# Row rates loaded instead of multiplied out, the end of the mixer stage reordered, and a shorter preparation, in a decoder layer

## The chip, the cores and the metric

The kernel runs on one core of one Trainium2 chip. The metric is the device time of one execution in microseconds (us); a kernel's time is the median of its runs.

## What is computed

A decoder layer on x of 4 x 512 x 128 (f32), three stages, each followed by a residual sum and a layer norm: a recurrent mixer, cross attention to a context of 154 rows, and a mixture of 15 experts (top 3) beside a shared one. The change touches the mixer most. Its reference, cut:

```python
dt = jnp.clip(jax.nn.softplus(params[..., 0] + dt_bias), DT_MIN, DT_MAX)
kd = K_MAX * jax.nn.sigmoid(params[..., 1])
A = jnp.exp(A_log)
...
S = 1.0 / (1.0 + dt_t[..., None] * k_t[..., None] + (dt_t * dt_t)[..., None] * A)
z = S[..., None] * (z - dtE * A[None, :, :, None] * s + dtE * (Bz_t[..., None] * u_t[:, :, None, :]))
s = s + dtE * z + dtE * (Bx_t[..., None] * u_t[:, :, None, :])
y = jnp.einsum('bhn,bhnd->bhd', Cz_t, z) + jnp.einsum('bhn,bhnd->bhd', Cx_t, s)
```

over 512 steps, 32 heads and 32 states a head, followed by `(y + skip * value) * silu(gate)` and the product with W_out.

## The kernel before

**Units.** The 32 heads lie in 8 groups of 4 (g = 0 to 7, 128 partitions = 4 heads x 32 states), four groups to a unit (u = 0, 1). The 512 steps are cut into 16 chunks of 32; inside a chunk the recurrence is turned into matrix products, and 16 small states a unit are chained from chunk to chunk.

**Preparation, once.** From one projection of all rows VectorE works out dt and dt times k (`dt_steps`, L628 to L654). SyncE writes them to scratch in DRAM in 64-byte pieces, in the order the recurrence wants (`store_rows`, L538, 8 DMAs a call pair), and loads them back broadcast over the 32 states (`load_coef`, L454); ScalarE multiplies one of the two planes by -A (`scale_coef`). VectorE convolves the first batch row (`head_conv`) and runs the unit 0 recurrence for it (`next_unit(dve, L)`, 31 steps of two operations). SyncE writes the rows of the other batch rows meanwhile.

**Loop over the 4 batch rows**, two blocks with a barrier behind each. In the first block each engine runs a list written out by hand:

- TensorE: `rates()` (L729), 8 products of 64 rows of contraction, then 32 products `bc(i)` (L741, L742; 128 rows, weights loaded by SyncE two groups ahead at L703), whose drains by ScalarE are the ring of two banks `act_ring`. The rates products are first in that ring; ScalarE takes the logarithm of each into `winv` (L1027), loads another function's table (L1111) and only then drains `bc(0)` (L1033, L1043).
- VectorE: the unit 1 recurrence of the same batch row (`products()`) with running sums of the logarithms in it (L1241, they need the logarithms of a unit), then `inverse_norms(0)` (L1248), which waits for `norm_roots(0)` (L1099) of ScalarE and so for `bc(15)`, then the groups 0 to 7.
- The end of the block, after group 7: ScalarE `scale_coef(0)`, `spread(0,2)`, `drain_dx(7)` (L1063), `spread(0,3)` (L1075), `own_blocks(1)` (L1091); VectorE the chain of unit 1 (L1273 to L1280, 44 steps) which waits for `drain_dx(7)` and for all of `spread(0,*)`, then `skipped`, `gated`, part of the next batch row's recurrence and the sums into `xres` (L1423, L1429); TensorE two casts (L776), `outputs(0,*)` (L873 own values, L877 states), the four `u_blocks(1)` (L767), keys and values of the attention, `outputs(1,*)`, and `mix()` (L1006), one product with W_out for each half, in two banks.

The second block is attention and experts; VectorE goes on with the next recurrence in its gaps (`next_unit`).

## Time and profile before

| | us |
|---|---|
| median of 3 runs | 1350.62 (1345.52 to 1355.63) |
| the profiled execution | 1357.53 |
| its span, first to last instruction | 1355.9 |
| TensorE busy | 1057.9 (78% of the span) |
| VectorE busy | 952.9 (70%) |
| ScalarE busy | 547.9 (40%) |
| mean granted TensorE clock | 0.774 of 2.4 GHz |

Busy shares are averages over stages with different limits. PE is TensorE, PEld its weight loads, DVE VectorE, ACT ScalarE, POOL GpSimd, SP SyncE; a q behind a name is that engine's instruction queue. A product in f32 appears as two records. In brackets stands the idle time of an engine ahead of an instruction, and what ended it; "issue" is idle time that no wait in the profile explains.

### The profile page before, as it was taken

The page shows a single profiled execution, that of the slowest core. Times are in us where ns is not written, and L with a number is a line of the kernel's source. Part 1 is how long each engine was busy: PE and PEld are TensorE (multiplying, and loading weights), DVE is VectorE, ACT ScalarE, POOL GpSimd, SP SyncE. Part 2 cuts the span into 40 slices and gives each one's busy share as a digit, 9 for nine tenths or more (in the row PEclk, how much of TensorE's full clock was granted, in tenths as well). Part 3 has the DMA queues.
Part 4 walks back from the last instruction along what each step waited for, and adds up shares of the span by engine and source line. Part 5 has one row for each costly group of instructions (what it writes and reads, how often), then busy time and mean ns, then how long its engine had stood idle before and what let it go on. Part 6 is the DMA issues. An engine that isn't in the chain of part 4 may idle for free. (4 is left out here: it accounts for less than half of the span.)

```text
span 1355.9 us, 41168 instructions
## 1 busy us (share of the span) xinstructions
PE 1057.9 (78%) x17956; PEld 634.3 (47%) x17956; DVE 952.9 (70%) x2337; ACT 547.9 (40%) x1102; POOL 43.5 (3%) x93
## 2 busy tenths in 40 slices
PE   1069987866969997876888999786696999786687
PEld 0023554644633455554553356554463445564454
DVE  5665866866867746885787485785786774787568
ACT  2245542544325541435334544254432554243532
POOL 0000100002000100000200010000200010000020
PEclk7559985856978995665896898686696999677579
DMA  4632103005011113001301111200501101300230
GB/s 121 119 72 62 33 23 68 8 3 163 1 51 47 32 34 73 3 8 61 103 8 59 47 34 38 53 8 3 163 1 51 47 32 34 72 8 4 96 68 8
DMA packets 37955, 65.09 MB, mean 48 GB/s; under 512 B 19585, under 2 KB 27266, under 8 KB 34050
## 3 DMA queue, kind: packets, MB, share of 16 engines
q1 hardware_dynamic: 33538, 62.05, 16.9%
q8 instruction: 146, 2.39, 0.8%
q10 hardware_dynamic: 4224, 0.26, 0.4%
q14 instruction: 47, 0.39, 0.1%
HBM read 59.93 MB, written 2.70 MB: 46 GB/s over the span
## 5 line engine op out<-in xcount | busy, mean ns | idle before, releaser
L843 PE MATMUL bank<-NT,kappa_sb 32*32 32x32 f32 x8192 | 131.4, 230 | 49.2 <-issue 43.8
L843 PEld LDWEIGHTS bank<-NT,kappa_sb 32*32 32x32 f32 x8192 | 123.4, 144 | 81.9 <-issue 69.0
L741 PE MATMUL bank<-vP,wbc_sb 128*128 128x512 f32 x256 | 144.7, 648 | 0.8 <-ACT coef L1023 0.8
L727 PE MATMUL bank<-dX_sb,wsel_sb 64*128 64x512 f32 x64 | 56.4, 1069 | 102.1 <-PEq L689 65.7
L742 PE MATMUL bank<-vP,wbc_sb 128*128 128x512 f32 x256 | 135.6, 612 | 0.0
L507 DVE TENSOR_TENSOR NT<-NT,prod 128x256 f32<-128x256 f32 x279 | 118.5, 425 | 6.7
L499 DVE TENSOR_TENSOR prod<-NT,coef 128x256 f32<-128x256 f32 x279 | 118.0, 423 | 5.6 <-PEq L694 1.3
L1573 ACT ACTIVATE room<-bank,um_sb 128x512 f32<-128x512 f32 x68 | 46.7, 686 | 112.3 <-PE bank L1501 112.3
L818 PE MATMUL bank<-eye_sb,kappa_sb 128*32 128x128 f32 x2048 | 86.9, 323 | 5.6 <-issue 4.9
L727 PEld LDWEIGHTS bank<-dX_sb,wsel_sb 64*128 64x128 f32 x64 | 19.4, 312 | 134.2 <-issue 117.1
L742 PEld LDWEIGHTS bank<-vP,wbc_sb 128*128 128x128 f32 x256 | 50.6, 197 | 65.3 <-issue 65.3
L818 PEld LDWEIGHTS bank<-eye_sb,kappa_sb 128*32 128x32 f32 x2048 | 72.1, 150 | 15.7 <-issue 11.1
L776 PE MATMUL bank<-rn,rn_pick_sb 32*128 32x256 f32 x256 | 68.3, 508 | 9.6 <-DVE rn L1254 8.5
L1529 PEld LDWEIGHTS bank<-NT,room 128*128 128x128 f32 x480 | 62.7, 191 | 27.6 <-issue 26.8
L1501 PE MATMUL bank<-prod,NT 128*128 128x512 f32 x136 | 74.2, 628 | 0.0
L1505 PE MATMUL bank<-prod,NT 128*128 128x512 f32 x136 | 72.9, 619 | 0.0
L741 PEld LDWEIGHTS bank<-vP,wbc_sb 128*128 128x128 f32 x256 | 45.2, 198 | 57.5 <-issue 48.8
L1648 DVE SCALAR_TENSOR_TENSOR room<-bank,room 128x128 f32<-128x128 f32 x240 | 67.5, 344 | 2.5
L1639 DVE SCALAR_TENSOR_TENSOR room<-bank,um_sb,room 128x512 f32<-128x512 f32 x68 | 50.8, 747 | 22.3 <-PE bank L1505 21.5
L1529 PE MATMUL bank<-NT,room 128*128 128x128 f32 x480 | 63.7, 276 | 0.0
L1248 DVE TENSOR_SCALAR rn<-rn 128x512 f32<-128x512 f32 x8 | 3.4, 427 | 83.4 <-ACT rn L1099 83.4
L1091 ACT ACTIVATE room<-bank,own_sb 128x128 f32<-128x128 f32 x128 | 35.0, 375 | 66.5 <-PE bank L767 66.5
(213 smaller groups left out, 1866.4 us busy)
## 6 DMA issues: line engine op xcount, KB each, us to landing
coef<-scr_coef SPq DMA_DIRECT2D x80, 256.0 KB, 7.9
wbc_sb<-in_Wbc SPq DMA_DIRECT2D x32, 512.0 KB, 3.6
NT<-in_fc1T SPq DMA_DIRECT2D x8, 1024.0 KB, 6.4
NT<-in_fc2T SPq DMA_DIRECT2D x4, 896.0 KB, 8.7
vP<-in_xT SPq DMA_DIRECT2D x8, 256.0 KB, 2.8
NT<-in_xT SPq DMA_DIRECT2D x1, 1024.0 KB, 5.0
xres<-in_x SPq DMA_DIRECT2D x4, 256.0 KB, 3.3
out_x<-room SPq DMA_DIRECT2D x4, 256.0 KB, 2.3
```

What stands on the lines that cost most here:

```text
L499: dve.tensor_tensor(step_a, NT[:, 2:4, past].unsqueeze(1).to_broadcast([128, 2, 2, M]), coef[:, :, now].unsqueeze(2).to_broadcast([128, 2, ...
L507: dve.tensor_tensor(NT[:, :, now].rearrange("p (r j) m -> p r j m", r=2), NT[:, 0:2, past].unsqueeze(1).to_broadcast([128, 2, 2, M]), step ...
L727: pe.matmul(P[k % 2][:, :], weights, moving, start=True, stop=True).then_inc(a_full, 1)
L741: pe.matmul(o[:, :], wbc_sb[:, slot, c, 0, :], vP[:, 0, :], start=True, stop=False)
L742: pe.matmul(o[:, :], wbc_sb[:, slot, c, 1, :], vP[:, 1, :], start=False, stop=True).then_inc(a_full, 1)
L776: ins = pe.matmul(bank[:, half * TH:half * TH + TH], weights, moving, start=True, stop=True)
L818: last = pe.matmul(o[32 * c:32 * c + 32, t * 128:t * 128 + 128], kappa[:, :, ch], eye_sb[:, :], start=True, stop=True)
L843: last = pe.matmul(o[r, ch * L:ch * L + L], kappa[r, :], q[r, :], start=(j == 0), stop=(j == 1))
L1501: pe.matmul(P[4 + i % 2][:, :], fc1_sb(e)[:, 128:256], x2T, start=True, stop=True).then_inc(hg_full, 1)
L1505: pe.matmul(P[6 + i % 2][:, :], fc1_sb(e)[:, 0:128], x2T, start=True, stop=True).then_inc(hx_full, 1)
L1529: last = pe.matmul(P[e % 2][:, t * 128:t * 128 + 128], act_a[:, i % 2, t * 128:t * 128 + 128], fc2_sb(e), start=True, stop=True)
L1648: dve.scalar_tensor_tensor(out=acc[:, t, :], in0=P[e % 2][:, t * 128:t * 128 + 128], scalar=comb[:, t, e:e + 1], in1=acc[:, t, :], op0=ALU ...
```

## The change

1. The factor 1 / (1 + dt k + dt² A) is split into 1 / (1 + dt k) and 1 / (1 + A dt² / (1 + dt k)). The first depends on the head alone: the preparation works out its running products (31 small VectorE operations) and loads them with the other factors. The second's argument is loaded broadcast into `winv` by 4 DMAs (`load_rates`, 2 MB in SBUF) in the block before, and ScalarE takes 8 logarithms from SBUF, its scale being -A. The 8 products of `rates()` are gone.
2. The rows are written plain, all batch rows in one DMA for each plane; DRAM-to-DRAM DMAs turn them into 64-byte order (`turn_rows`): 16 in the preparation, on two queues (SyncE's and ScalarE's), and 16 in each iteration on SyncE's, behind the second and the fourth weight load.
3. The end of the first block is reordered on TensorE and ScalarE: own outputs apart from and ahead of those of the states, casts behind the outputs of unit 0, both halves of the product with W_out summed in one bank (one VectorE sum instead of two), the square root's table loaded ahead of its use, keys and values last.
4. The second layer norm's transposes wait for one quarter each; the loop's branch carries a prefetch hint on each engine.

Two more kinds of load grow: 8 instead of 6 DMAs in `load_factors`, 8 instead of 4 in `load_last`; the second `transitions` operation of GpSimd covers twice the elements. The diff, cut (8 leading spaces of each line removed):

```diff
-def load_coef(sp, slot, u):
-
-    for k in range(2):
...
+def turn_rows(queue, slot, k, u):
+
+    plain = scr_rows[bass.ds(slot * 32 + (ROWS * k + 16 * u), 16), :].rearrange("(s h) (t c) -> h s t c", h=HG, c=NC)
+    turned = scr_coef[bass.ds(slot * 16 + (2 * k + u) * HG, HG), :].rearrange("h (t s c) -> h s t c", s=UG, c=NC)
+    for h in range(HG):
+        queue.dma_start(turned[h], plain[h]).then_inc((turned_rows, turned_widths)[k][u], 16)
...
+def load_coef(queue, slot, u, k):
+
+    for h in range(HG):
+        queue.dma_start(coef[32 * h:32 * h + 32, k, u * UT:(u + 1) * UT],
+                        scr_coef[bass.ds(slot * 16 + (2 * k + u) * HG + h, 1), :]
+                        .to_broadcast([NS, UT])).then_inc((coef_loaded, widths_loaded)[k][u], 16)
 def scale_coef(act, u):
-    act.wait_ge(coef_loaded[u], 16 * 2 * HG)
+    act.wait_ge(coef_loaded[u], 16 * HG)
...
-def load_wk(sp, slot):
-    sp.dma_start(wk, scr_wk[bass.ds(slot * 64, 64), :]).then_inc(wk_loaded, 16)
+def load_rates(sp, slot):
+
+    rows = scr_rate[bass.ds(slot * 32, 32), :].rearrange("(g h) t -> h g t", h=HG)
+    for h in range(HG):
+        sp.dma_start(winv[32 * h:32 * h + 32, :].rearrange("p (g t) -> p g t", g=G),
+                     rows[h].unsqueeze(0).to_broadcast([NS, G, T])).then_inc(rates_loaded, 16)
+
+def log_rates(act):
+
+    for g in range(G):
+        act.activation(winv[:, g * T:(g + 1) * T], winv[:, g * T:(g + 1) * T], ACT.Ln,
+                       bias=unit_sb[:, :], scale=neg_a[:, g:g + 1]).then_inc(rates_done, 1)
...
+            sp.dma_start(dt_sb[rows, 0:TH],
+                         scr_decay[bass.ds(slot * 32, 32), first:first + TH]).then_inc(late_loaded, 16)
...
+    last = scr_decay[bass.ds(slot * 32, 32), T:T + 2 * NC].rearrange("(g h) (k c) -> h g k c", h=HG, k=2)
...
+        for k in range(2):
+            sp.dma_start(dt_last[32 * h:32 * h + 32, k * G * NC:(k + 1) * G * NC].rearrange("p (g c) -> p g c", g=G),
+                         last[h][:, k, :].unsqueeze(0).to_broadcast([NS, G, NC])).then_inc(late_loaded, 16)
...
+            dve.wait_ge(widths_loaded[0], 16 * HG)
...
-def store_rows(queue, b, k, u, done):
-
-    queue.wait_ge(dt_steps, (DT_STEPS - 4, DT_STEPS)[k])
-    for s in range(UG):
-        row = 32 * b + 16 * u + 4 * s
...
+def store_rows(sp, k):
+
+    sp.wait_ge(dt_steps, (DT_PAIRS, DT_BOTH)[k])
+    sp.dma_start(scr_rows[ROWS * k:ROWS * k + 128, :], (wide_d, wide_c)[k]).then_inc(plain_rows[k], 16)
...
-        store_rows(sp, 0, 0, 0, first_rows[0])
-        store_rows(sp, 0, 1, 0, first_rows[0])
-        sp.wait_ge(first_rows[0], 16 * 2 * UG)
-        load_coef(sp, 0, 0)
...
+        store_rows(sp, 0)
+        sp.wait_ge(plain_rows[0], 16)
+        turn_rows(sp, 0, 0, 0)
+        sp.wait_ge(turned_rows[0], 16 * HG)
+        load_coef(sp, 0, 0, 0)
+        turn_rows(sp, 0, 0, 1)
+        sp.wait_ge(dt_steps, DT_RATES)
+        sp.dma_start(scr_rate[0:128, :], wide_q).then_inc(first_widths, 16)
+        sp.dma_start(scr_ext[0:128, :], dt_ext).then_inc(first_widths, 16)
+        sp.wait_ge(turned_rows[1], 16 * HG)
+        load_coef(sp, 0, 1, 0)
+        sp.wait_ge(dt_steps, DT_STEPS)
+        sp.dma_start(scr_decay[0:128, :], decay_ext).then_inc(first_widths, 16)
+        sp.wait_ge(first_widths, 48)
+        load_rates(sp, 0)
...
-        sp.wait_ge(first_rows[1], 16 * 2 * UG)
-        load_coef(sp, 0, 1)
-        for k in range(2):
-            for u in range(U):
-                store_rows(sp, 1, k, u, scratch)
-        for b in range(1, B):
-            rows = slice(32 * b, 32 * b + 32)
...
+        dve.reciprocal(log_p, widths).then_inc(dt_steps, one(dt_steps))
...
+        dve.scalar_tensor_tensor(out=wide_e, in0=sig_k, scalar=K_MAX, in1=widths,
+                                 op0=ALU.mult, op1=ALU.mult).then_inc(dt_steps, one(dt_steps))
+        dve.scalar_tensor_tensor(out=wide_q, in0=widths, scalar=-1.0, in1=widths,
+                                 op0=ALU.mult, op1=ALU.mult).then_inc(dt_steps, one(dt_steps))
...
+        dve.reciprocal(wide_e, wide_e).then_inc(dt_steps, one(dt_steps))
+        after()
+        dve.tensor_tensor(wide_q, wide_q, wide_e, ALU.mult).then_inc(dt_steps, one(dt_steps))
+        assert made(dt_steps) == DT_RATES
+        for t in range(1, L):
+            after()
+            dve.tensor_tensor(wide_e[:, t * NC:(t + 1) * NC], wide_e[:, t * NC:(t + 1) * NC],
+                              wide_e[:, (t - 1) * NC:t * NC], ALU.mult).then_inc(dt_steps, one(dt_steps))
+        after()
+        dve.tensor_copy(decay_ext[:, T:T + NC], wide_e[:, T - NC:T]).then_inc(dt_steps, one(dt_steps))
+        dve.tensor_tensor(decay_ext[:, T + NC:T + 2 * NC], wide_e[:, T - NC:T], widths[:, T - NC:T],
+                          ALU.mult).then_inc(dt_steps, one(dt_steps))
...
+        store_rows(act, 1)
+        act.wait_ge(plain_rows[1], 16)
+        turn_rows(act, 0, 1, 0)
+        act.wait_ge(turned_widths[0], 16 * HG)
+        load_coef(act, 0, 0, 1)
+        act.wait_ge(prep_dve, 5)
         scale_coef(act, 0)
+        turn_rows(act, 0, 1, 1)
         head_silu_steps(act)
         head_silu(act)
-        for b in range(2, B):
-            for k in range(2):
-                for u in range(U):
-                    store_rows(act, b, k, u, other_rows)
+        act.wait_ge(turned_widths[1], 16 * HG)
+        load_coef(act, 0, 1, 1)
         scale_coef(act, 1)
+        act.wait_ge(widths_loaded[1], 16 * HG)
...
-with nc.Fori(0, B) as b:
+with nc.Fori(0, B, hint_back_edge=True) as b:
...
+                if g in (1, 3):
+                    for k in range(2):
+                        turn_rows(sp, b + 1, k, g // 2)
...
-            load_coef(sp, b + 1, 0)
+            sp.wait_ge(turned_rows[0], 16 * HG)
+            sp.wait_ge(turned_widths[0], 16 * HG)
+            for k in range(2):
+                load_coef(sp, b + 1, 0, k)
...
-            sp.wait_ge(state_steps, CHAIN_STEPS)
-            load_wk(sp, b + 1)
-            sp.wait_ge(late_loaded, 16 * 10)
-            sp.wait_ge(wk_loaded, 16)
+            sp.wait_ge(late_loaded, 16 * 16)
+            sp.wait_ge(turned_rows[1], 16 * HG)
+            sp.wait_ge(turned_widths[1], 16 * HG)
...
+            def own_outputs(u):
+
+                pe.wait_ge(mask_done, UG * (u + 1))
+                pe.wait_ge(a_free, a_at[("ub", u, CT - 1)] + 1)
+                for ch in range(NC):
+                    t, c = divmod(ch, CT)
+                    for m in range(UG):
+                        pe.matmul(P[6 + u][32 * m:32 * m + 32, ch * L:ch * L + L],
+                                  u_bd(u)[:, c, t, m * 32:m * 32 + 32],
+                                  gm(u * UG + m)[:, ch * L:ch * L + L], start=(ch == 0), stop=(ch == 0),
+                                  skip_group_check=True)
+
             def outputs(u, b):
-                if b == 0:
-                    pe.wait_ge(mask_done, UG * (u + 1))
                 pe.wait_ge(xbd_done, HG * (NC // SPREAD * u + b + 1))
-                for ch in range(SPREAD * b, SPREAD * b + SPREAD):
...
-                    for j in range(2 if ch else 0):
+                for ch in range(max(SPREAD * b, 1), SPREAD * b + SPREAD):
+                    for j in range(2):
                         for m in range(UG):
...
-            rates()
             for i in range(16):
                 bc(i)
                 if i % 4 == 0 and i:
...
-            channel_cast(("fy", 0), 64)
-            channel_cast(("fy", 1), 64)
+            u_block(1, 0)
+            u_block(1, 1)
+            own_outputs(0)
+            u_block(1, 2)
             outputs(0, 0)
+            u_block(1, 3)
             outputs(0, 1)
             outputs(0, 2)
             outputs(0, 3)
-            u_blocks(1)
+            channel_cast(("fy", 0), 64)
+            channel_cast(("fy", 1), 64)
...
-            def mix():
-                for k in range(2):
-                    pe.wait_ge(yf_steps, 4 * (k + 1))
-                    for t in range(TT):
-                        last = pe.matmul(P[2 + k][:, t * 128:t * 128 + 128], yfT[:, k, t * 128:t * 128 + 128],
-                                         wout_sb[:, k, :], start=True, stop=True)
-                    last.then_inc(mix_full, 1)
...
-            keys()
-            values()
+            def mix(k):
+
+                pe.wait_ge(yf_steps, 4 * (k + 1))
+                for t in range(TT):
+                    last = pe.matmul(P[2][:, t * 128:t * 128 + 128], yfT[:, k, t * 128:t * 128 + 128],
+                                     wout_sb[:, k, :], start=(k == 0 and t == 0),
+                                     stop=(k == 1 and t == TT - 1), skip_group_check=True)
+                last.then_inc(mix_full, 1)
+
+            own_outputs(1)
             outputs(1, 0)
             outputs(1, 1)
+            mix(0)
             outputs(1, 2)
             outputs(1, 3)
-            mix()
+            keys()
+            mix(1)
+            values()
...
-            for g in range(G):
-                log_rates(g)
-            act.activation(rstd[:, 0:1], floor_sb[:, :], ACT.Sqrt)
+            log_rates(act)
+            act.activation(aside_sb[:, :], floor_sb[:, :], ACT.Sqrt)
...
+            spread(0, 2)
+            spread(0, 3)
+            drain_dx(7)
+            own_blocks(1)
+            spread(1, 0)
             scale_coef(act, 0)
-            spread(0, 2)
-            drain_dx(7)
-            spread(0, 3)
-            own_blocks(1)
+            spread(1, 1)
+            spread(1, 2)
+            spread(1, 3)
+            head_silu_steps(act)
+            act.wait_ge(yf_steps, 5)
+            head_silu(act)
+            act.activation(aside_sb[:, :], floor_sb[:, :], ACT.Sqrt)
             act.wait_ge(qkv_full, 1)
             act.activation(kcT, P[4][:, 0:S], ACT.Identity, bias=bqk_sb[:, 1:2]).then_inc(qkv_done, 1)
+            act.wait_ge(ln_steps, 1 + 2 * TT)
+            act.activation(rstd[:, :], mv[:, :, 1], ACT.Sqrt, bias=eps_sb[:, :]).then_inc(ln_root, 1)
             act.wait_ge(qkv_full, 2)
             act.activation(v_sb[0:SH].rearrange("p j d -> p (j d)"), P[5][0:SH, 0:256],
                            ACT.Copy).then_inc(qkv_done, 1)
-            spread(1, 0)
-            spread(1, 1)
-            head_silu_steps(act)
-            spread(1, 2)
-            spread(1, 3)
-            act.wait_ge(yf_steps, 5)
-            head_silu(act)
-            act.wait_ge(ln_steps, 2 + 2 * TT)
-            act.activation(rstd[:, :], mv[:, :, 1], ACT.Sqrt, bias=eps_sb[:, :]).then_inc(ln_root, 1)
...
@@ -1419,14 +1467,10 @@
             gated(0)
             skipped(1)
             next_unit(dve, 6)
-            dve.wait_ge(mix_full, 1)
-            dve.tensor_tensor(xres[:, :, :], xres[:, :, :], P[2][:, :].rearrange("p (t d) -> p t d", t=TT),
-                              ALU.add).then_inc(ln_steps, one(ln_steps))
             gated(1)
...
-            load_coef(sp, b + 1, 1)
+            for k in range(2):
+                load_coef(sp, b + 1, 1, k)
+            load_rates(sp, b + 1)
+            sp.wait_ge(rates_loaded, 16 * HG)
...
-            pe.wait_ge(x_steps, X_STEPS)
             for t in range(TT):
+                pe.wait_ge(x_steps, X_STEPS - TT + t + 1)
                 last = pe.transpose(P[1][:, t * 128:t * 128 + 128], xres[:, t, :], eye_sb[:, :])
```

## Rows read from the trace of the kernel before

**Rows 1.** Windows, first iteration: us, busy (x instructions) of each engine, clock, DMA share, GB/s

```profile
79.40:97.00 17.60, 17.47 (x20) 6.38 (x21) 15.90 (x57) 8.26 (x11) 0.00 (x0) 0.50 0.25 79
97.00:128.00 31.00, 31.00 (x125) 12.87 (x123) 17.21 (x70) 17.32 (x32) 0.00 (x0) 0.99 0.18 53
...
275.10:307.60 32.50, 23.34 (x770) 15.47 (x763) 19.31 (x62) 16.92 (x44) 0.00 (x0) 0.61 0.01 3
```

**Rows 2.** Timeline of TensorE, head of iteration 1: start, length, engine, line, operation, count

```profile
79.53 13.99 PE L727 MATMUL bank<-dX_sb,wsel_sb 64*128 64x512 f32 x16 [65.74 <-PEq L689]
93.45 2.07 PE L741 MATMUL bank<-vP,wbc_sb 128*128 128x512 f32 x2
```

**Rows 3.** Timeline of ScalarE, the same stretch

```profile
79.43 1.28 ACT L1027 ACT_TABLE_LOAD   x1 [5.00 <-PEq L689]
81.61 0.69 ACT L1027 ACTIVATE winv<-bank,unit_sb 128x512 f32<-128x512 f32 x1 [0.90 <-PE bank L727]
...
94.27 1.28 ACT L1111 ACT_TABLE_LOAD   x1
...
97.27 0.60 ACT L1033 ACTIVATE kappa_sb<-bank 128x512 f32<-128x512 f32 x1 [1.51 <-PE bank L742]
```

**Rows 4.** Timeline of VectorE, where the recurrence of unit 1 is done, iteration 1

```profile
129.08 0.43 DVE L1248 TENSOR_SCALAR rn<-rn 128x512 f32<-128x512 f32 x1 [14.29 <-ACT rn L1099]
```

**Rows 5.** Timeline of all engines, the first back edge

```profile
394.09 0.41 SPq L697 DMA_DIRECT2D xres<-in_x  x1
...
396.18 1.28 ACT L1027 ACT_TABLE_LOAD   x1 [7.89 <-issue]
396.47 0.90 SPq L703 DMA_DIRECT2D wbc_sb<-in_Wbc  x2
...
397.68 4.63 PE L727 MATMUL bank<-dX_sb,wsel_sb 64*128 64x512 f32 x5 [12.27 <-issue]
```

**Rows 6.** DMA issues: tile, queue, count, KB each, median us to landing

```profile
coef<-scr_coef SPq DMA_DIRECT2D x80, 256.0 KB, 7.9
wbc_sb<-in_Wbc SPq DMA_DIRECT2D x32, 512.0 KB, 3.6
```

**Rows 7.** Timeline of TensorE, end of the first block, iteration 1

```profile
275.12 3.84 PE L776 MATMUL bank<-rn,chan_sb 32*128 32x256 f32 x8
...
282.87 0.22 PE L873 MATMUL bank<-winv,room 128*32 128x32 f32 x1 [1.28 <-issue]
...
286.60 0.37 PE L877 MATMUL bank<-NT 128*32 128x32 f32 x9 [1.95 <-issue]
...
287.60 2.08 PE L767 MATMUL bank<-u_tok,tiled_sb 32*128 32x512 f32 x4
...
311.72 1.16 PE L1006 MATMUL bank<-wout_sb,prod 128*128 128x128 f32 x8 [2.11 <-DVE prod L1413]
```

**Rows 8.** Timeline of VectorE, end of the first block, iteration 1

```profile
277.34 0.29 DVE L1275 TENSOR_TENSOR moved_sb<-phi,wbc_sb 128x128 f32<-128x128 f32 x1 [4.30 <-ACT NT L1075]
...
289.66 0.75 DVE L1399 SCALAR_TENSOR_TENSOR prod<-vT,skip_sb,wbc_sb 128x512 f32<-128x512 f32 x1
...
309.65 0.69 DVE L1423 TENSOR_TENSOR xres<-xres,bank 128x512 f32<-128x512 f32 x1 [11.04 <-PE bank L1006]
...
313.30 0.68 DVE L1429 TENSOR_TENSOR xres<-xres,bank 128x512 f32<-128x512 f32 x1
```

**Rows 9.** Timelines of SyncE and VectorE in the preparation

```profile
18.86 7.99 SPq L544 DMA_DIRECT2D scr_coef<-NT  x8
...
19.35 3.35 DVE L648 RECIPROCAL NT<-NT 128x512 f32<-128x512 f32 x1
...
42.48 0.17 DVE L493 MEMSET NT<- 128x128 f32 x1 [11.28 <-ACT coef L465]
...
79.54 0.17 DVE L493 MEMSET NT<- 128x128 f32 x1 [8.30 <-PEq L689]
```

**Rows 10.** Timeline of TensorE, second layer norm, iteration 1

```profile
332.93 1.11 PE L1487 MATMUL bank<-eye_sb,xres 128*128 128x128 f32 x4 [4.51 <-DVE xres L413]
```

More of the change, by code:

```diff
@@ L42 @@
 LN_STEPS = 2 * TT + 1 + TT
-DT_STEPS = 3 + (LOG_TERMS - 1) + 1 + 2 + 4
+DT_PAIRS = 4 + (LOG_TERMS - 1) + 1
+DT_BOTH = DT_PAIRS + 3
+DT_RATES = DT_BOTH + 5
+DT_STEPS = DT_RATES + (L - 1) + 2
 REC_STEPS = 2 + 2 * (L - 1)
@@ L59 @@
 ZZ, ZS, SZ, SS = range(4)
+ROWS = (B + 1) * 32
 class Counts:
@@ L88, in ub @@
         return [("ub", u, c) for c in range(CT)]
-    act = [("w", g) for g in range(G)] + bc(0, 20)
+    act = bc(0, 20)
     act += kt(0) + bc(20, 22) + [("ut", 0)] + bc(22, 24)
@@ L533, in build @@
         exp_dt, sig_k, log_p, wide_c = (part(1, i) for i in range(4))
-        wide_d, wide_k, wide_q = (part(2, i) for i in range(3))
+        wide_d, wide_q = part(2, 0), part(2, 1)
+        decay_ext = NT[:, 3, UT:UT + T + 2 * NC]
+        wide_e = decay_ext[:, 0:T]
         dt_ext = NT[:, 3, UT + 1024:UT + 1024 + NC + T]
-        n_in = 16 * (len(CONSTS) + 12)
+        n_in = 16 * (len(CONSTS) + 10)
         first = {key: i for i, key in enumerate(HEAD)}
-        def store_rows(queue, b, k, u, done):
-            queue.wait_ge(dt_steps, (DT_STEPS - 4, DT_STEPS)[k])
-            for s in range(UG):
-                row = 32 * b + 16 * u + 4 * s
-                first_row = 16 * b + (2 * k + u) * 4
-                queue.dma_start(
-                    scr_coef[first_row:first_row + 4, :].rearrange("h (t s c) -> h t s c", s=UG, c=NC)[:, :, s, :],
-                    by_step((wide_d, wide_c)[k][row:row + 4, :])).then_inc(done, 16)
+        def store_rows(sp, k):
+            sp.wait_ge(dt_steps, (DT_PAIRS, DT_BOTH)[k])
+            sp.dma_start(scr_rows[ROWS * k:ROWS * k + 128, :], (wide_d, wide_c)[k]).then_inc(plain_rows[k], 16)
         with nc.Block() as block:
@@ L643, in _ @@
                 dve.tensor_tensor(wide_d, widths, dt_ext[:, 0:T], ALU.mult).then_inc(dt_steps, one(dt_steps))
-                dve.tensor_tensor(wide_q, widths, widths, ALU.mult).then_inc(dt_steps, one(dt_steps))
+                assert made(dt_steps) == DT_PAIRS
+                dve.reciprocal(log_p, widths).then_inc(dt_steps, one(dt_steps))
                 dve.wait_ge(dt_drained, 2)
-                dve.scalar_tensor_tensor(out=wide_k, in0=sig_k, scalar=K_MAX, in1=widths,
-                                         op0=ALU.mult, op1=ALU.mult).then_inc(dt_steps, one(dt_steps))
-                dve.reciprocal(log_p, widths).then_inc(dt_steps, one(dt_steps))
                 after()
@@ L761, in norm_sums, with u_block @@
                             last.then_inc(norm_acc, 1)
[L763 to L770 removed]
+                    def u_block(u, c):
+                        k = a_at[("ub", u, c)]
+                        pe.wait_ge(a_free, k - 1)
+                        pe.matmul(P[k % 2][:, :].rearrange("p (t m) -> p t m", t=TT),
+                                  tiled_sb[32 * c:32 * c + 32, :],
+                                  u_tok[32 * c:32 * c + 32, :, :],
+                                  start=True, stop=True).then_inc(a_full, 1)
                     def half_cast(bank, weights, moving, half):
@@ L952, in _ @@
                     rn_cast(5, BZ, 1)
-                    u_blocks(0)
+                    for c in range(CT):
+                        u_block(0, c)
                     u_turn(1)
@@ L1446, in _ @@
                                  fc2T[:, 14:17, :]).then_inc(ffn_in, 16)
-                    load_coef(sp, b + 1, 1)
+                    for k in range(2):
+                        load_coef(sp, b + 1, 1, k)
+                    load_rates(sp, b + 1)
+                    sp.wait_ge(rates_loaded, 16 * HG)
                     sp.wait_ge(acc_steps, ACC_STEPS)
```

115 lines of the change are left out of this document (40 added, 75 removed).

## The prediction

> **What bounds the kernel now.** I read the busy shares of the page first (TensorE 78%, VectorE 70%), and they decide nothing: no engine is full everywhere, so each stage has to be asked which wait ends last in it. The timelines answer that, at the four places that the change touches: the preparation, the head of an iteration, the end of its first block, and the back edge.
>
> *Head.* From 79.40 to 97.00 TensorE is busy all the time, at half clock (0.50), and from 97 on at full clock [rows 1]. For 13.99 us of it, it makes the 8 rates products, 1.75 us each; `bc(0)` starts at 93.45 [rows 2]. ScalarE takes a table, takes 8 logarithms as the products come, takes another table, and drains `bc(0)` at 97.27, 17.8 us behind its first instruction [rows 3]. VectorE finishes its recurrence early and then waits 14.29 us for the norms of groups 0 to 3 [rows 4]. So TensorE sets the end of this stage, and VectorE has 14 us to give.
>
> *Back edge.* SyncE issues its first load of the second iteration at 394.09, the weights' load at 396.47; ScalarE starts at 396.18, TensorE at 397.68 [rows 5]. At the loop's entry TensorE and ScalarE start together (79.53 and 79.43) [rows 2, 3]. So a back edge costs ScalarE 2.1 and TensorE 3.6 us more than SyncE.
>
> *End of the first block.* VectorE's chain starts at 277.34, 4.30 us after its last work, behind a ScalarE `spread`; `skipped(0)` starts at 289.66. Then it waits 11.04 us for the first product with W_out, up to 309.65; the last sum into `xres`, behind which the layer norm stands, starts at 313.30 [rows 8]. TensorE is busy 23.34 of 32.50 us there, ScalarE 16.92, VectorE 19.31 [rows 1]: nobody is full, the order is the limit. TensorE makes the two casts (3.84), the outputs of unit 0 (278.96 to 287.60, with two idle stretches of 1.28 and 1.95 that no wait explains), then the own blocks, keys, values, outputs of unit 1, and last the product with W_out at 311.72 [rows 7].
>
> *Preparation.* VectorE's long piece, 31 recurrence steps, starts at 42.48 behind the scaled coefficients and is done 8.30 us before 79.54, at 71.24; the rest is SyncE's queue of 8-DMA stores at 1 us each (7.99) [rows 9].
>
> **The change, part by part** (against the profiled execution's 1357.53 us).
>
> *Rates, head of the iteration.* Removed: 8 products, 13.99 us of TensorE [rows 2]. What is late next? (a) ScalarE: table 1.28, eight logarithms out of SBUF at about 0.6 (0.69 each from a bank, which overlap a little), table 1.28, and the small root 0.2: 7.6 us [rows 3]. (b) `bc(0)`: its weights were hidden under the rates products and no longer are. Issue to landing 3.6 us [rows 6], issue about 1.2 us behind the start at the entry: start at 5, and two products at half clock are 3.8 (2.07 for one, the next 1.9 later) [rows 2]: ready at 8.8. So (b) decides, narrowly, and `bc(0)` is drained at 8.8 instead of 17.8: 9 us less in iteration 1. In iterations 2 to 4 the drain stood at 397.68 + 13.99 + 3.8 = 415.5, or 21.4 behind SyncE's first issue; now the weights are issued 2.4 behind it [rows 5], land at 6.0 and `bc(0)` is ready at 9.8, ScalarE being at 2.1 + 7.6 = 9.7: 11.6, of which I leave 0.6 for two weight loads that land together: 11. The late start of TensorE is hidden behind the landing. Sum: 9 + 3 x 11 = 42. VectorE gives it all: 14.29 of slack [rows 4], 3 us remain.
>
> This supposes that the clock rises as soon as it did. It rose at 97, behind the first 128-row products, and did not in 14 us of 64-row ones [rows 1, 2]. I take it that the new `bc(0)` and `bc(1)` bring it up equally. The Trainium skill, TensorE: Matmul & The Clock Gate, Part 1, says that the default state is throttled and that sustained activity releases the throttle; by that rule the new head is warm behind its first products, as in my sum, though the 14 us of the 64-row products do not obey it. The rule's failure there is what gives the first rival its chance.
>
> *Turning the rows in the loop.* Sixteen DMAs of 128 pieces of 64 bytes an iteration, on the queue of the weight loads, 8 behind the second and 8 behind the fourth. The trace has no such DRAM-to-DRAM DMA; the nearest, the stores of the same 64-byte pieces, take 1.0 us of queue each [rows 9]. At that price SyncE is free 11 to 12 us behind its start, before it may load group 2's weights (`bc(3)` done, about 15); those are needed at `bc(8)`, some 8 us later, and land in 3.6 [rows 6]. Hidden. From below nothing; the cover is used up at about 2 us each (rival 3).
>
> *Contention.* 2 MB more of `load_rates` in the expert block, where little is waiting, and six more small loads in the middle of the first block, where TensorE has idle stretches put down to issue. I put 1 us an iteration on it (0 to 3): +4.
>
> *End of the first block.* VectorE's chain no longer waits for `spread(0,3)`: 1.7 us earlier, done at 288.0 instead of 289.7. The rest of VectorE's list is the same except that one of two sums and the wait for it are gone. If TensorE kept up, VectorE would do `skipped(0)`, `gated(0)`, `skipped(1)` (4.1 us, as from 289.66) and its 6 recurrence steps (4.9), `gated(1)` (1.4), two more recurrence steps (1.7) and the sum at about 301: 12.4 less than 313.30 [rows 8]. Does TensorE keep up? From 275.12, in the new order: two own blocks 2.1; own outputs and states of unit 0: 8.64 less the two stalls, 5.4; two more own blocks, singly, 1.7 each; casts 3.84; outputs of unit 1 5.4; first half of the product with W_out 1.2 to 2: 21.7, so 297; with the stalls of 1.3 to 2 us, which come about every 250 instructions, at least two a unit: 303.5 [rows 7]. ScalarE is not in the way: the same 16.92 us in 28 [rows 1]. Then `gated(1)` 1.4, two steps 1.7, and the sum at 306: 7.3 less, and I take 7.5. Ends: 12.4 (no stall counts) and 4 (stalls and waits add). Times four: 30 (16 to 50). Keys, the second half of the product and the square root's table lie under VectorE's steps.
>
> *Transposes by quarter.* Of the 1.11 us behind the last scaling [rows 10] three quarters go: 0.8 x 4 = 3.
>
> *Back edge hint.* What TensorE's late start costs is hidden already; left are SyncE's late weights (2.4 behind its start, where the entry has 1.2) and the start of ScalarE. 0 to 2.1 us for each of three edges; I take 1: 3. The Trainium skill, Runtime: NRT & Kernel Launch, Instruction fetch mechanics, says that a taken branch out of the window breaks the sequential prefetch and the engine waits for a fetch; the 2.1 and 3.6 us of rows 5 agree. By its rule alone the hint would be worth up to 3.6 an edge, 11 in all, instead of 3.
>
> *Preparation.* VectorE has more to do: a reciprocal 3.35 more [rows 9], a few full-width operations, and 31 dependent operations on 128x16 at about 0.2 each, 6.3. But the steps start where the coefficients allow: convolution done at about 41.3, coefficients (one store, 4 turns at 1.0, 4 loads landing within 7.9 [rows 6, 9]) scaled at about 39 and the other plane by 41. So the recurrence starts at 41.3 instead of 42.48 and ends at 70.1. Behind it there was SyncE up to 79; now SyncE has 60 stores fewer and is done at about 60. The loop starts 0.9 later, at 71: 8.4 less. If the second plane lands late by 5 us, 3 less; it cannot be more than the 8.3 that VectorE waited plus 1.2.
>
> Sum: 8.4 + 42 + 30 + 3 + 3 - 4 = 82.4. Profiled: 1357.5 - 82.4 = 1275. The median of the runs shown is 6.9 below the profiled execution: 1268.
>
> **Rivals.**
>
> 1. *The clock rises as late as before, by the wall* (some 18 us behind the start). Then about 9 us more of `bc` run at half clock and make half of what they would: 4.7 us an iteration, 19 in all: 1287. For it: the rise came 17.6 us behind the start [rows 1]. Against: it came behind the first full-height products.
> 2. *TensorE keeps up at the end of the block*, because own outputs and long products give it time to run ahead: 12.4 instead of 7.5: 20 more, 1248. For it: the stalls lie in dense stretches only. Against: two in each unit of the trace.
> 3. *Turning starves the weights (the other side).* A DRAM-to-DRAM DMA of 64-byte pieces that holds the queue x us delays group 2's weights by 8 (x - 2) and group 4's by 8 (x - 1.7). The gain of 82 is gone (20.6 an iteration) at x = 3.1; slower than before by 1% at x = 3.35: 1364. The nearest row has 1.0. The Trainium skill, DMA: Bandwidth & Descriptors, Specifications, says that below 512 bytes a transfer is read, modified and written; it speaks against pieces of 64 bytes, and the stores of rows 9 show its price for one side, not for both.
> 4. *The gain is taken back*: the head's time is eaten by late weights and the end's by stalls, x about 2.8: within 1% of before, 1345.
>
> **How the numbers follow.** My case 0.68 (1250 to 1286), rival 1 0.12, rival 2 0.12, rival 3 0.04, rival 4 0.04. From 1240 to 1295 the first three are nearly whole; the tails of my own case (both ends bad: 42 to 30, 30 to 16) bring what is left out to 0.2. Over 1% (13.5 us, about what a measurement of this kernel tells from no change) faster: 0.92, within 0.04, slower 0.04.
>
> **What the changed profile would show.** Right: `bc(0)` drained about 9 to 10 us behind SyncE's first issue; clock 1.00 behind the first products of `bc`; VectorE's wait ahead of L1248 cut from 14 to about 3; the one sum into `xres` 33 us behind the last mask instead of 41; the loop's first instruction at 71. Wrong: TensorE waiting for wbc_sb at `bc(8)` or `bc(16)`; VectorE starting its recurrence in the preparation later than 45; outputs of unit 1 waiting for ScalarE.

## The result, and the profile after

The changed kernel takes 1278.93 us (median of 4 runs, 1267.09 to 1283.69), the kernel before 1353.12 on the same chip (4 runs, 1345.52 to 1356.31): ratio 0.9446 [0.9367, 0.9525]. Forecast were 1268 and a range of 1240 to 1295. The profiled execution is the shortest of the four, 1267.09 us with a span of 1265.5; that of before was above its median. So the stages below sum to more (90.4 us) than the medians differ (74).

**The head.** Timelines of SyncE, TensorE and ScalarE, changed kernel, iteration 1 (start, length, engine, line, operation, count, in brackets the idle time before and what ended it):

```profile
75.58 0.44 SPq L735 DMA_DIRECT2D xres<-in_x  x1
...
76.64 0.90 SPq L741 DMA_DIRECT2D wbc_sb<-in_Wbc  x2
77.94 7.35 SPq L468 DMA_DIRECT2D scr_coef<-scr_rows  x8
90.40 8.39 SPq L741 DMA_DIRECT2D wbc_sb<-in_Wbc  x2
```
```profile
81.42 2.07 PE L781 MATMUL bank<-vP,wbc_sb 128*128 128x512 f32 x2 [69.00 <-DMA wbc_sb<-in_Wbc]
```
```profile
76.30 1.28 ACT L493 ACT_TABLE_LOAD   x1 [20.71 <-issue]
77.60 5.75 ACT L493 ACTIVATE winv<-winv,unit_sb,neg_a 128x512 f32<-128x512 f32 x8
83.36 1.28 ACT L1156 ACT_TABLE_LOAD   x1
...
85.24 0.60 ACT L1079 ACTIVATE kappa_sb<-bank 128x512 f32<-128x512 f32 x1 [0.38 <-PE bank L782]
```

`bc(0)` is drained 9.7 us behind SyncE's first issue, where it was 17.6 (17.8 behind ScalarE's own start, [rows 3]). The weights land 4.8 us after their issue, and the 8 turning DMAs (0.92 each) are off the queue at 85.3. Then the windows of the same stretch and of the block's end (us, busy of PE, PEld, DVE, ACT, POOL, then clock, DMA share, GB/s), which answer to [rows 1]; the clock is at 1.00 from 88, not from 97:

```profile
80.00:84.00 4.00, 2.58 (x3) 1.17 (x4) 3.79 (x13) 3.98 (x6) 0.00 (x0) 0.50 0.52 170
84.00:88.00 4.00, 4.00 (x9) 1.73 (x8) 3.89 (x17) 2.96 (x6) 0.00 (x0) 0.86 0.07 8
88.00:97.00 9.00, 9.00 (x36) 3.76 (x35) 8.74 (x38) 4.64 (x10) 0.00 (x0) 1.00 0.17 58
...
264.30:294.00 29.70, 24.95 (x827) 17.82 (x826) 23.41 (x72) 18.61 (x44) 0.00 (x0) 0.68 0.02 4
```

VectorE's wait for the norms, 14.29 us in [rows 4], is 6.89 now:

```profile
116.72 0.43 DVE L1296 TENSOR_SCALAR rn<-rn 128x512 f32<-128x512 f32 x1 [6.89 <-ACT rn L1145]
```

**The end of the first block.** TensorE, then VectorE, iteration 1; they answer to [rows 7] and [rows 8]. L806 are the own blocks, L921 the outputs:

```profile
265.59 2.08 PE L806 MATMUL bank<-u_tok,tiled_sb 32*128 32x512 f32 x4
...
276.21 0.83 PE L921 MATMUL bank<-NT 128*32 128x32 f32 x41 [1.43 <-issue]
...
285.13 0.74 PE L921 MATMUL bank<-NT 128*32 128x32 f32 x35 [1.34 <-issue]
...
288.88 0.89 PE L921 MATMUL bank<-NT 128*32 128x32 f32 x43 [0.18 <-issue]
```
```profile
263.03 0.69 DVE L1410 TENSOR_TENSOR winv<-bank,causal_sb 128x512 f32<-128x512 f32 x1 [1.08 <-PE bank L882]
266.14 0.29 DVE L1323 TENSOR_TENSOR moved_sb<-phi,wbc_sb 128x128 f32<-128x128 f32 x1 [2.42 <-ACT wbc_sb L1109]
...
289.81 0.69 DVE L1458 TENSOR_TENSOR wbc_sb<-bank,wbc_sb 128x512 f32<-128x512 f32 x1 [2.03 <-PE bank L921]
...
292.86 0.68 DVE L1473 TENSOR_TENSOR xres<-xres,bank 128x512 f32<-128x512 f32 x1
```

From the last mask (263.03) to the last sum into `xres` (292.86) it is 29.8 us, where it was 40.9. VectorE's wait of 11.04 has become one of 2.03.

**The preparation.** VectorE, SyncE, and ScalarE's queue:

```profile
36.35 4.06 DVE L458 SCALAR_TENSOR_TENSOR raw_sb<-raw_sb,cw_sb 128x512 f32<-128x512 f32 x6
45.24 0.17 DVE L521 MEMSET NT<- 128x128 f32 x1 [4.83 <-DMA coef<-scr_coef]
```
```profile
33.54 1.73 SPq L473 DMA_DIRECT2D coef<-scr_coef  x4
```
```profile
33.34 1.78 ACTq L473 DMA_DIRECT2D coef<-scr_coef  x4
```

The convolution is done at 40.4, and then VectorE waits 4.83 us for coefficients: for the second plane, whose load on ScalarE's queue starts at 33.34 and has landed at 45.09. The first plane is loaded and scaled by 37.9.

**Where the time went.** Each stage is a difference of two starts in the timelines (the last one ends with the span in iteration 4); an entry is the sum over the four iterations, and a column adds up to the span. "Again" is the changed kernel once more, the first experiment.

| stage (us) | before | after | again |
|---|---|---|---|
| ahead of the loop | 79.7 | 75.6 | 75.8 |
| SyncE's first issue to `norm_roots(0)` | 204.9 | 163.7 | 163.8 |
| to the start of VectorE's chain of unit 1 | 601.5 | 594.8 | 606.7 |
| to the last sum into `xres` | 145.0 | 108.0 | 108.9 |
| to the attention's residual sum | 63.0 | 62.5 | 65.5 |
| to the output's store | 245.4 | 243.6 | 243.5 |
| to the next first issue | 16.5 | 17.3 | 17.3 |

So the head gave 41 us and the end of the block 37, plus an earlier start of the chain: 3.11 us behind the last mask (266.14 - 263.03) where it was 4.98, 7.5 in four iterations. In the third stage the change touches, besides this start, little but small loads and a GpSimd operation; it differs by 12 us between two executions of one kernel.

### The profile page after: what moved, and what is told of

Read it like the earlier page. It is cut to its first block and busy times, and to the rows that moved or that the text cites. A ratio compares the mean times of both kernels' runs of the same rounds, so it can differ in the third digit from the quotient of the medians.

```text
span 1265.5 us, 41419 instructions
## 1 busy us (share of the span) xinstructions
PE 992.8 (78%) x17892; PEld 606.2 (48%) x17892; DVE 960.3 (76%) x2367; ACT 548.9 (43%) x1105; POOL 44.9 (4%) x93
## 5 line engine op out<-in xcount | busy, mean ns | idle before, releaser
L1340 DVE TENSOR_TENSOR coef<-coef,bank 128x512 f32<-128x512 f32 x24 | 16.5, 686 | 56.3 <-PE bank L815 52.1
L1289 DVE TENSOR_TENSOR winv<-winv 128x64 f32<-128x64 f32 x248 | 54.6, 220 | 2.7
L1074 ACT ACTIVATE coef<-bank 128x512 f32<-128x512 f32 x64 | 37.3, 598 | 42.2 <-PE bank L857 42.2
L1121 ACT ACTIVATE NT<-Xh,own_sb 128x256 f32<-128x256 f32 (+1 forms) x128 | 51.2, 493 | 0.0
```

Of the source, the lines that this page charges most:

```text
L1289: dve.tensor_tensor(rates[:, :, t + 1, :], rates[:, :, t + 1, :], rates[:, :, t, :], ALU.add).then_inc(sums_done, one(sums_done))
```

## The experiments

### The changed kernel once more

> The changed kernel once more, as the measure for the others on the same chip. Its four times were 1267.09 to 1283.69 us, with the profiled execution the shortest. If the profiled execution was an ordinary one, the span is again near 1266 and the median near 1270; if the median of 1279 is the ordinary case, the profile shows some 10 us more in stages that no edit touched.

Measured: 1280.65 us (4 runs, 1275.18 to 1283.43) beside 1346.89 of before, ratio 0.9487 [0.9454, 0.952]. So the median of 1279 is the ordinary case, and the first profile was a short execution. The profiled execution is 16 us longer than the one shown above, and 12 us of that lie in the third stage of the table, 3 in the attention. One place of it in iteration 2, windows of the run again, then of the changed kernel's first profile:

```profile
419.40:423.40 4.00, 3.96 (x8) 1.68 (x8) 2.07 (x2) 0.00 (x0) 0.00 (x0) 0.51 0.00 0
...
427.40:431.40 4.00, 4.00 (x8) 1.53 (x7) 3.97 (x5) 2.51 (x4) 1.78 (x2) 0.71 0.00 0
```
```profile
420.00:424.00 4.00, 4.00 (x14) 1.74 (x15) 2.69 (x3) 1.35 (x3) 0.00 (x0) 1.00 0.00 0
```

In both, TensorE's next instruction, at 419.44 and 419.98, has waited 2.12 us for VectorE with the clock at 1.00 ahead of it. In the one the clock falls to 0.50 behind that wait and stays there for about 10 us; in the other it doesn't. The stage from `norm_roots(0)` to `norm_roots(1)` is 65.89 us with the fall, 61.55 without, and over the four iterations 256.7 against 248.1: 8.6 of the 16 us. Why the clock falls behind the wait in one execution and not in the other, these traces don't show. The spread sets a limit: a change of 5 us doesn't show in a total here, it has to be read in its own stage.

### Without the prefetch hint

```diff
-with nc.Fori(0, B, hint_back_edge=True) as b:
+with nc.Fori(0, B) as b:
```

> Only the prefetch hint on the loop's branch is taken away. Theory (the record's): the hint is worth 3 us in all, because TensorE's late start is hidden behind the landing of its first weights. In the changed kernel's trace ScalarE and VectorE start within 0.3 us of SyncE at a back edge, where they were 2.1 and 2.6 us late; the eight logarithms and their tables then end 0.5 us ahead of the first product. Without the hint ScalarE should be 2.1 us late again and the first drain 1.5 to 2 us later in iterations 2 to 4: 5 us in all. Rival: nothing of it is seen, the weights decide: 0. Rival: each edge costs the 3.6 us that TensorE was late before: 11.

Measured: 1266.59 us (4 runs, 1261.53 to 1272.85), ratio 0.9396 [0.9353, 0.944] to before: 14 us below the run again on the same chip, where 5 above it were expected. The first back edge without the hint, all engines, and then ScalarE's first drain behind it:

```profile
374.51 0.41 SPq L735 DMA_DIRECT2D xres<-in_x  x1
375.12 1.56 SPq L737 DMA_DIRECT2D ctx_sb<-in_ctxT  x1
376.62 1.28 ACT L493 ACT_TABLE_LOAD   x1 [7.97 <-issue]
376.73 1.20 SPq L741 DMA_DIRECT2D wbc_sb<-in_Wbc  x2
377.06 0.17 DVE L521 MEMSET NT<- 128x128 f32 x1 [7.05 <-issue]
```
```profile
385.08 0.58 ACT L1079 ACTIVATE kappa_sb<-bank 128x512 f32<-128x512 f32 x1
```

And the same edge of the changed kernel, with the hint:

```profile
374.59 1.28 ACT L493 ACT_TABLE_LOAD   x1 [5.72 <-PEq L1722]
374.89 0.41 SPq L735 DMA_DIRECT2D xres<-in_x  x1
375.06 0.17 DVE L521 MEMSET NT<- 128x128 f32 x1 [4.83 <-PEq L1722]
...
375.49 1.38 SPq L737 DMA_DIRECT2D ctx_sb<-in_ctxT  x1
...
376.92 0.90 SPq L741 DMA_DIRECT2D wbc_sb<-in_Wbc  x2
```
```profile
385.02 0.60 ACT L1079 ACTIVATE kappa_sb<-bank 128x512 f32<-128x512 f32 x1 [1.87 <-PE bank L782]
```

With the hint ScalarE starts 0.3 us ahead of SyncE and VectorE 0.2 behind it, without it 2.1 and 2.6 behind: the hint alone removes this late start. (The Trainium skill, Runtime: NRT & Kernel Launch, Instruction fetch mechanics, has a taken branch wait for a fetch when its target isn't in the window; the two traces fit that, with 2 to 2.6 us, though no row names a fetch.) But it ended nothing that sets the stage. The weights go out 2.0 us (hint) and 2.2 us (none) behind SyncE's first issue, because the load of the context ahead of them holds the queue for 1.4 to 1.6 us; TensorE waits for their landing in both. The first drain comes 10.1 and 10.6 us behind SyncE; without the hint it waits for nothing but ScalarE's own list, and over the three edges it is 0.6 us later, where 1.5 to 2 were expected. `norm_roots(0)` is at 41.11 and 41.08, in all four iterations 163.7 and 163.9. So the hint is worth nothing in its stage, as the first rival had it, and the 5 us expected of it didn't come. The 14 us lie elsewhere: 11.5 of the 15.5 us between the two profiles are in the third stage of the table (595.2 against 606.7), 3.4 in the attention, where the clock varies. By its profile this kernel takes as long as the first profile of the changed kernel (spans 1266.0 and 1265.5). But all four executions without the hint (1261.5 to 1272.9) lie below all four with it on the same chip (1275.2 to 1283.4); on the chip of the result those with it took 1267.1 to 1283.7. Whether VectorE's and ScalarE's later start moves the falls of the clock systematically, or four executions happened to miss them, stays open.

### TensorE's and ScalarE's order of before, all else changed

```diff
-u_block(1, 0)
-u_block(1, 1)
+channel_cast(("fy", 0), 64)
+channel_cast(("fy", 1), 64)
 own_outputs(0)
-u_block(1, 2)
 outputs(0, 0)
-u_block(1, 3)
...
-channel_cast(("fy", 0), 64)
-channel_cast(("fy", 1), 64)
+for c in range(CT):
+    u_block(1, c)
...
+keys()
+values()
 own_outputs(1)
 outputs(1, 0)
 outputs(1, 1)
-mix(0)
 outputs(1, 2)
 outputs(1, 3)
-keys()
+mix(0)
 mix(1)
-values()
```

and on ScalarE `scale_coef(0)` ahead of `spread(0, *)`, `drain_dx(7)` ahead of `spread(0, 3)`, the drains of keys and values ahead of `spread(1, *)`, and no square root's table ahead of its use. The one bank, the one sum and own outputs as a block of their own stay.

> TensorE's and ScalarE's lists of the end of the first block in the order of before (casts first, own outputs directly ahead of the states, own blocks behind the outputs of unit 0, keys and values ahead of the outputs of unit 1, both halves of the product with W_out last; ScalarE's spread and table order too). The one bank, the one sum and all else stay. Theory: the order alone gave the 10.9 us an iteration between TensorE's last chunk inputs and the sum into xres, and the one sum less gave little: 40 to 44 us longer. The record's theory of the size (TensorE's stalls eat a third of it): 30. If the single bank mattered, less than 35 would come back.

Measured: 1301.64 us (4 runs, 1299.89 to 1307.02), ratio 0.9669 [0.9637, 0.9702], 21 us above the run again. From the chain's start to the last sum it is 132.0 us in four iterations, against 108.9 (again) and 145.0 (before). So the order gives 23 us of the 36, and what this kernel keeps the other 13; with the chain's earlier start, 6 us of which go back too, it is 29 of 43. The 40 to 44 us expected didn't come back, so the theory that the order alone gave the gain and the one sum little failed. TensorE and VectorE of this run, iteration 1:

```profile
284.35 0.88 PE L1036 MATMUL bank<-ctx_sb,wqkv_sb 128*128 128x154 f32 x2
...
294.72 1.15 PE L921 MATMUL bank<-NT 128*32 128x32 f32 x64 [1.92 <-ACT NT L1119]
296.32 1.15 PE L921 MATMUL bank<-NT 128*32 128x32 f32 x64 [0.45 <-ACT NT L1119]
```
```profile
297.53 0.69 DVE L1455 TENSOR_TENSOR wbc_sb<-bank,wbc_sb 128x512 f32<-128x512 f32 x1 [8.71 <-PE bank L921]
...
300.58 0.68 DVE L1470 TENSOR_TENSOR xres<-xres,bank 128x512 f32<-128x512 f32 x1
```

Three things are to be seen. In the order of before TensorE waits for ScalarE's `spread` (2.4 us in the last two rows, 0.7 in one more), and in the new one, whose idle stretches are all put down to issue, it doesn't: from the stage's first block to the end of the outputs TensorE idles 7.8 us with the old order, 3.0 with the new. Keys and values, 3.1 us from 284.35, stand ahead of unit 1's outputs. And `gated(1)` starts as soon as the outputs are done, while in the kernel before it stood in VectorE's list behind the first of two sums, and so behind a product with W_out. The kernel before, VectorE, between the two sums of [rows 8]:

```profile
310.26 0.68 DVE L1410 TENSOR_TENSOR wbc_sb<-bank,wbc_sb 128x512 f32<-128x512 f32 x1
```

Its outputs' last products start before 307.6; `gated(1)` could have started there, and the first sum at 309.65 holds it until 310.26. That makes about 2.5 of the 3.3 us an iteration that this kernel keeps; TensorE's stretch is 0.9 us shorter. The sum's part is read from these rows, as no run puts the second sum back alone; nor does a run part TensorE's order from ScalarE's, but for the casts below.

### The two casts ahead of unit 0's outputs

```diff
+channel_cast(("fy", 0), 64)
+channel_cast(("fy", 1), 64)
 u_block(1, 0)
...
 outputs(0, 3)
-channel_cast(("fy", 0), 64)
-channel_cast(("fy", 1), 64)
```

> Of the new order only the two casts go back to the front of the stage, ahead of the own blocks of unit 1. Theory: TensorE is the bound of this stage (VectorE waits only 2.0 us for the last outputs), and its work is the same in another order, so the last outputs come at the same time; but the own blocks reach ScalarE 3.8 us later, ScalarE's list (18.6 us busy in 28) moves with them, and spread for unit 1 comes up to 3.8 us later while TensorE has 6 us of own work ahead of the first of them: 0 to 1 us an iteration, 0 to 4 in all. Rival: ScalarE is the hidden bound; then all 3.8 come back: 15 us.

Measured: 1276.76 us (4 runs, 1271.24 to 1284.45), ratio 0.9478 [0.9429, 0.9527], and 108.7 us from the chain's start to the last sum (again: 108.9). Where the 3.84 us of casts stand doesn't matter, as expected: TensorE has to make all of it ahead of `gated(1)` either way.

### Products ahead of the head's first, of 64 and of 128 rows

Two kernels; the 8 products go to a bank that is not read.

```diff
+for n in range(8):
+    pe.matmul(P[5][:, :], eye_sb[0:64, :], vP[0:64, 0, :], start=True, stop=True)
 for i in range(16):
     bc(i)
```

and the same with 128 in place of 64.

> The changed kernel with eight products more at the head of each iteration, of 64 rows of contraction and 512 columns, into a bank that nobody reads; they need nothing, so TensorE starts with SyncE. Theory: products of 64 rows keep TensorE busy but do not raise its clock. The eight take 1.75 us each, 14 us at half clock, bc(0) then runs at half clock too and is drained some 17.8 us behind SyncE's first issue, as in the kernel before, instead of 9.7; norm roots of unit 0 come 8 us later: about 48.5 instead of 40.9 us behind the start, 30 us in all. Rival: busy time counts, whatever the rows; then the clock is up within the first products, the eight take about 10 us, and it costs no more than the run with 128 rows.

> The same eight products with all 128 rows. Theory: the clock rises behind the first two, the eight take about 10 us, bc(0) and bc(1) run at full clock behind them, and the norm roots of unit 0 come 2 to 3 us later than in the changed kernel (43.5 instead of 40.9 us behind SyncE's first issue): 10 us in all. Rival (the record's first): the clock rises some 18 us behind the start whatever is done; then this run is as long as the one with 64 rows.

Measured: 1291.08 us with 64 rows (one execution, span 1289.4; before 1347.78 on that chip), 1260.55 with 128 (span 1258.9). From SyncE's first issue to `norm_roots(0)`: 48.0 to 48.7 us with 64 rows, 41.3 to 41.8 with 128, 40.3 to 41.4 in the changed kernel. TensorE and windows with 64 rows, then with 128:

```profile
75.42 14.01 PE L932 MATMUL bank<-vP,eye_sb 64*128 64x512 f32 x16 [62.61 <-PEq L727]
...
88.00:92.00 4.00, 4.00 (x5) 1.17 (x4) 3.90 (x17) 0.00 (x0) 0.00 (x0) 0.50 0.00 0
```
```profile
75.37 8.99 PE L932 MATMUL bank<-vP,eye_sb 128*128 128x512 f32 x16 [62.37 <-PEq L727]
...
75.50:80.00 4.50, 4.50 (x7) 1.96 (x8) 4.16 (x12) 3.76 (x5) 0.00 (x0) 0.59 0.66 189
80.00:84.00 4.00, 4.00 (x11) 1.81 (x10) 3.79 (x13) 3.98 (x6) 0.00 (x0) 1.00 0.46 148
```

TensorE is busy without a gap in both. Behind 14.01 us of 64-row products the clock is still at 0.50, and it rises behind the first `bc` products (0.95 from 92 to 96), as in the kernel before; with 128-row products it is at 1.00 by 80 us, when the first kernel is still at 0.50. So the clock of the head doesn't rise at a fixed time behind the start, which was the forecast's first rival: it rose 17.6 us behind the start in the kernel before, and it is up by 80 us, 4.6 behind their start, with the 128-row products. (The Trainium skill, TensorE: Matmul & The Clock Gate, Part 1, has sustained activity release the throttle; the 128-row run agrees, the 64-row run doesn't: 14 us of it released nothing.) The 64-row products cost 30 us in all, as expected. The 128-row products cost only about 0.7 us an iteration, where 2 to 3 were expected, since 9 us of TensorE ahead of `bc(0)` nearly fit under the weights' landing and the logarithms. The total of 1260.55 can't be called a gain from them: its third stage is short in every iteration (588.2 us), but so is that of the 64-row kernel (591.7). In both, `norm_roots(0)` to `norm_roots(1)` takes 61.6 to 61.7 us in all eight iterations, where the two other kernels run on that chip have 61.6 to 66.9. Whether products at the head keep the clock from falling there, one execution of each can't decide.

### Three times the turning

Behind each 8 turning DMAs stand 16 more of the same kind, into a spare buffer.

```diff
 for k in range(2):
     turn_rows(sp, b + 1, k, g // 2)
+for n in range(2):
+    for k in range(2):
+        turn_spare(sp, b + 1, k, g // 2, n)
```

> Behind each eight turning DMAs of an iteration sixteen more of the same kind, into scratch that nobody reads: 24 at 0.92 us of queue. Theory: they hold SyncE's queue as 8 DMAs of 2.75 us would, 22 us, and the weights of groups 2 and 4 come late; by the record's formula 8 x (2.75 - 2) + 8 x (2.75 - 1.7) = 14.4 us an iteration, 58 in all, less what other slack takes: 45 to 60 longer, with TensorE waiting for wbc_sb at bc(8) and bc(16). Rival: the queue issues ahead and the DMAs run beside each other, the cost is only in issue; same sign, under 20.

Measured: 1284.02 us (one execution, span 1282.4), and 42.8, 46.2, 43.9 and 45.8 us from SyncE's first issue to `norm_roots(0)`, where 40.9 is the mean of the changed kernel: 15 us in all. SyncE and TensorE, iteration 1:

```profile
85.85 11.50 SPq L477 DMA_DIRECT2D scr_spare<-scr_rows  x16
```
```profile
100.96 1.12 PE L794 MATMUL bank<-vP,wbc_sb 128*128 128x512 f32 x2 [1.96 <-DMA wbc_sb<-in_Wbc]
...
122.73 1.29 PE L794 MATMUL bank<-vP,wbc_sb 128*128 128x512 f32 x2 [4.07 <-DMA wbc_sb<-in_Wbc]
```

The third rival's mechanism exists: the weights go out late, TensorE waits for them at `bc(8)` and at `bc(16)`, and behind the second wait the clock falls. Its price is about a quarter of the 58 us of the formula. A part of that is the queue time: at 0.92 us for eight and 0.72 for each of the sixteen spare ones, the formula gives 8.2 us an iteration, 33 in all (an estimate from these rows), still twice what was measured. So the formula overrates the delay, and rival 3 would have needed more queue time a DMA than it says. With the 8 that the kernel has, the queue is free at 85.3, 5 us ahead of the next weight load (90.40).

### The preparation's two loads one behind the other

```diff
 sp.wait_ge(turned_rows[1], 16 * HG)
+sp.wait_ge(widths_loaded[0], 16 * HG)
 load_coef(sp, 0, 1, 0)
```

> In the preparation SyncE's load of the second unit's coefficients (1 MB) waits until the first unit's second plane (1 MB, ScalarE's queue) has landed. In the changed kernel they were issued together at 33.3 and 33.5 us and the plane that VectorE waits for landed at 45.2, 10.5 us behind its issue. Theory: the two share the engines' time; alone the plane lands in 6 to 7, VectorE starts its 31 steps at 41.0 (end of the convolution) instead of 45.24, and the loop 4 us earlier. Rival: the plane's landing is its own cost; nothing changes there.

Measured: 1280.59 us (one execution, span 1279.0). SyncE's load of unit 1, VectorE's start and the loop's first instruction:

```profile
40.37 1.73 SPq L473 DMA_DIRECT2D coef<-scr_coef  x4
...
71.95 0.43 SPq L736 DMA_DIRECT2D xres<-in_x  x1
```
```profile
40.67 0.17 DVE L521 MEMSET NT<- 128x128 f32 x1
```

The recurrence starts right behind the convolution, at 40.67 instead of 45.24, and the loop at 71.95 instead of 75.58. The last of the plane's four DMAs lands 5.6 us behind its issue, where it took 10.4. So the wait of 4.83 us came from two loads of 1 MB that ran beside each other, though VectorE needed only one of them. The total doesn't show the 3.6 us: the third stage is 606.9 us in this execution. Between this run and the first profile of the changed kernel 12 us of that stage and 6 at the end of the block stand against 3.6 won.

## Why the prediction was right, and where it wasn't

The forecast of 1268 lies within the four runs, at their lower end, and 11 us below their median. Its sum was 82.4 us from profile to profile; the two profiles of the changed kernel give 90.4 and 74.4. Their difference is no term of the sum: 12 of the 16 us lie in the middle of the iterations, and 8.6 of these in the one stage in which the clock falls more often.

*Head, 42 forecast, 41 measured.* The terms hold: rates products gone, `bc(0)` drained at 9.7 us in iteration 1 and 10.1 in iteration 2 (forecast 8.8 and 9.8), decided by the landing of the weights and not by ScalarE, narrowly. Two sizes were off: landing 4.8 us (forecast 3.6) and a logarithm 0.72 (forecast 0.6). VectorE's remaining wait, 6.9 to 7.6 us, is larger than the 3 foretold: in iteration 1 the forecast's own 9 us would leave 5, and in the later ones the hint, which lets VectorE start earlier, adds about 2 (without it the wait is 4.9 to 5.5). The clock rose with the first `bc` products, as assumed; the two runs with products ahead show why the first rival fell.

*End of the first block, 30 forecast, 44.5 measured (37.0 and 7.5): the term that was mis-sized.* The forecast had TensorE done with 21.7 us of work and about 6.5 us of stalls, "at least two a unit". Measured are 24.1 us from the first own block (265.59) to the end of the outputs (289.7), with idle stretches of 1.43, 1.34 and 0.18: the work was right, and half of the stalls weren't there. I had carried over the stalls of the kernel before as if they belonged to the products. For unit 0 the trace puts them down to issue, and of that kind about 3 us stayed. For unit 1 it names ScalarE's `spread`; the kernel before, TensorE:

```profile
299.16 0.44 PE L873 MATMUL bank<-winv,room 128*32 128x32 f32 x16 [1.94 <-ACT NT L1075]
...
304.35 0.27 PE L873 MATMUL bank<-winv,room 128*32 128x32 f32 x8 [2.16 <-ACT NT L1075]
```

So the step "ScalarE is not in the way" was wrong of the old order, and the new order of ScalarE removes these waits; the run with the old order has them again. (By its own terms the sum was 303.5 + 3.1 = 306.6, 6.7 us less and not 7.3.) TensorE was done 4.1 us earlier than its sum of 28.2, and that is the difference between 7.5 and 11.1. So the end came out near the second rival (12.4 an iteration) with 11.1.

*Preparation, 8.4 forecast, 4.1 measured.* Of the step "coefficients scaled at about 39 and the other plane by 41" the second half failed: the scaled ones were there at 37.9, the other plane at 45.1. The number of loads was counted, not that two of them run at once; the run with one behind the other gives 3.6 us back. The forecast had named this ("if the second plane lands late by 5 us, 3 less").

*Hint, 3 forecast, nothing measured in its stage* (and nothing of the 11 that a wait of 3.6 us an edge would have given). I took SyncE's late weights for something that the hint removes; they are the issue of the context's load. What the hint really removes, 2.1 to 2.6 us of ScalarE's and VectorE's start, lies under the landing of the weights.

*Transposes, 3 forecast, 1.8 measured* for the whole stage to the store. *Contention, +4 forecast:* of the third stage's 601.5 us the earlier chain takes 7.5; 594.8 leaves 1 us for contention in one execution, 12.7 in the other, and the latter is in good part clock, so this term can't be told from the spread. *Turning:* hidden, as forecast, at 0.92 us a DMA where 1.0 was taken from the stores.

So the total was right partly by luck: a term too small by 14.5 us (end of the block) stands against three too large by 8.5 (preparation, hint, transposes), and what is left is within the spread of 16 us between two profiles. The range of 1240 to 1295 held, but the total alone confirms none of the terms; the stages do.

## What to carry to other kernels

Stalls read in the trace of before belong to an order, not to the work: ask of each what the other engine had to do first, and leave it out of the sum if the change moves that. If an instruction starts late, look first for what stands ahead of it on its own queue, and whether anything waits for it. Where an execution spreads by 8 us either way, a change of 4 us is judged by its own stage in the trace, and the total is left alone.

## What the runs showed of the hardware

- TensorE busy for 14.01 us with 64-row products kept its clock at 0.50; with 128-row products of the same shape otherwise it was at 1.00 within 4.6 us (one execution each, four iterations).
- The same kernel loses or keeps the clock behind one and the same wait of 2.12 us: 4.3 us in that place, and 8.6 of the 16 us between two profiled executions in the stage around it.
- A DMA from DRAM to DRAM of 128 pieces of 64 bytes holds its queue for 0.92 us, or 0.72 each for 16 that follow directly.
- Two broadcast loads of 1 MB, issued together from two queues, delay each other: the last DMA of the one took 10.4 us to land beside the other, and 5.6 alone.
- One and the same load of the context holds SyncE's queue for 0.36 us at the loop's entry and for 0.6 to 1.9 us behind a back edge, in all ten traces, with the hint and without.
